# Cross-attention with four score banks and the logits of all head groups side by side

### What is the reference?

```python
# x, ctx: (16, 128, 128); 16 heads of 8 features; frac: (16, 128)
def xattn(q_in, ctx, frac):                       # cross-attention, once
    Q, K, V = heads(q_in @ Wq.T + bq), heads(ctx @ Wk.T + bk), heads(ctx @ Wv.T + bv)
    logits = einsum('bhqd,bhkd->bhqk', Q, K) * 8 ** -0.5
    D = clip(frac[:, None, :] - frac[:, :, None], -0.2, 0.2)
    bias = alpha_pos * maximum(D, 0) + alpha_neg * minimum(D, 0)      # per head
    probs = softmax(gamma * logits + delta * bias, axis=-1)
    return merge(probs @ V) @ Wo.T + bo

x = x + tanh(g_xattn) * xattn(layernorm(x), ctx, frac)
z = layernorm(x)
for i in range(6):                                # local attention (window 32, 16 heads of 64) and GEGLU
    z = attn_layer(shift_tokens(z), ...) + z
    z = ffn_layer(shift_tokens(z), ...) + z
return x + tanh(g_ffn) * z
```

### What does the change do?

The four head groups' scores get four banks: the two of before, the bank of transposes in and the second projection bank. The input transposes and the output projection share one bank, and the values of even and odd batches go to the same bank. The bias of groups 0 and 1 is put ahead of the logits, the logits of all four groups follow one another, and the bias of groups 2 and 3 comes later in the slot. The orders of ScalarE and VectorE in a slot of cross-attention are changed with it, and its loop is written out. The orders in the layers' slots are changed in some places, among them those of the last slot (front_on false). Layer orders that move nothing else are cut here.

```diff
-        x_pv_ps = [proj_ps[1], pv_ps]
+        x_pv_ps = [pv_ps[:, 0:128], pv_ps[:, 0:128]]
+        x_s_ps = [s_ps[:, 0], s_ps[:, 1], tr_ps[:], proj_ps[1][:]]
+        x_in_ps, x_y_ps = y_ps[:, 0:256], y_ps[:, 256:384]
...
# TensorE
             def x_inputs(T, par):
                 pe.wait_ge(ctx_ld[par], (T - par) * 8 + 16)
                 pe.wait_ge(xin_ready, T + 1)
-                pe.transpose(tr_ps[:, 0:128], x_in[:, par], ident[:])
-                pe.transpose(tr_ps[:, 128:256], c_in[:, par], ident[:]).then_inc(xt_full, 1)
+                if after(T, 4):
+                    pe.wait_ge(xy_ready, T - 3)
+                pe.transpose(x_in_ps[:, 0:128], x_in[:, par], ident[:])
+                pe.transpose(x_in_ps[:, 128:256], c_in[:, par], ident[:]).then_inc(xt_full, 1)
...
-            def x_scores(T, par, g):
...
-                x_bias(T, par, g, True)
...
-                x_logits(T, par, g, False).then_inc(s_full, 1)
-                x_logits(T, par, g + 1, True)
-                x_bias(T, par, g + 1, False).then_inc(s_full, 1)
+            def x_scores_front(T, par):
+
+                pe.wait_ge(d_split, T + 1)
+                for g in range(2):
+                    if not after(T, 1):
+                        pe.wait_ge(diag_ready, g + 1)
+                    else:
+                        pe.wait_ge(masked, T * 4 + (g - 3))
+                    x_bias(T, par, g, True)
+
+            def x_scores_logits(T, par):
+                pe.wait_ge(xk_ready, T + 1)
+                if after(T, 1):
+                    pe.wait_ge(masked, T * 4)
+                for g in range(NG):
+                    mm = x_logits(T, par, g, g >= 2)
+                    if g < 2:
+                        mm.then_inc(s_full, 1)
+
+            def x_scores_back(T, par):
+                for g in range(2, NG):
+                    if not after(T, 1):
+                        pe.wait_ge(diag_ready, g + 1)
+                    x_bias(T, par, g, False).then_inc(s_full, 1)
 
             def x_values(T, par, g):
 
                 pe.wait_ge(pt_evac, T * 4 + (g + 1))
                 if g == 0:
                     pe.wait_ge(xv_ready, T + 1)
-                    if after(T, 2):
-                        pe.wait_ge(xo_evac, T - 1)
+                    if after(T, 1):
+                        pe.wait_ge(xo_evac, T)
...
             def x_slot(T, par, first=False, second=False, front_on=True):
                 if front_on:
                     x_inputs(T + 1, 1 - par)
-                x_scores(T, par, 0)
+                x_scores_front(T, par)
+                x_scores_logits(T, par)
                 if not first:
                     x_p_transpose(T - 1, 2)
                     x_values(T - 1, 1 - par, 1)
                 if not first and not second:
-                    x_out_project(T - 2)
-                if front_on:
-                    x_project(T + 1)
+                    x_out_project(T - 2, T + 2 if front_on else NB)
                 if not first:
                     x_p_transpose(T - 1, 3)
-                x_scores(T, par, 2)
-                if not first:
                     x_values(T - 1, 1 - par, 2)
+                x_scores_back(T, par)
                 x_p_transpose(T, 0)
                 if not first:
                     x_values(T - 1, 1 - par, 3)
+                if front_on:
+                    x_project(T + 1)
                 x_p_transpose(T, 1)
                 x_values(T, par, 0)
...
-            with pe.Fori(1, NB // 2 - 1) as pair:
+            for pair in range(1, NB // 2 - 1):
                 x_slot(pair * 2, 0)
                 x_slot(pair * 2 + 1, 1)
...
# TensorE, a layer's slot
-                    scores(T, par, 1)
-                    if front_on:
-                        project(T + 1, 2)
                     if not front_on:
                         f_transpose(0, tr_ps)
-                    if front_on:
+                    scores(T, par, 1)
+                    if front_on:
+                        project(T + 1, 2)
                         project(T + 1, 3)
...
# ScalarE, a slot of cross-attention
                 x_exps(T, 1)
+                x_p_out(T, 0)
                 if front_on:
                     x_qk_out(T + 1, 1 - par)
-                x_p_out(T, 0)
-                x_exps(T, 2)
                 x_p_out(T, 1)
                 if not first:
                     x_att_out(T - 1, 1 - par)
+                x_exps(T, 2)
                 x_exps(T, 3)
...
# VectorE, a slot of cross-attention
                 x_mask(T, par, 0)
+                if front_on and not last_front:
+                    x_normalise(T + 2, par)
                 if not first:
                     x_sums_inverse(T - 1, 3)
                 x_minima(T, 0)
...
                 x_minima(T, 1)
-                if front_on:
-                    x_clip(T + 1, 1 - par)
-                if front_on and not last_front:
-                    x_normalise(T + 2, par)
                 x_sums_inverse(T, 0)
-                if front_on:
-                    x_signs(T + 1, 1 - par)
...
+                x_mask(T, par, 2)
+                x_sums_inverse(T, 1)
+                if front_on:
+                    x_clip(T + 1, 1 - par)
+                x_minima(T, 2)
+                if front_on:
+                    x_signs(T + 1, 1 - par)
+                    x_value_out(T + 1, 1 - par)
+                x_mask(T, par, 3)
+                x_gate_bias(T)
...
-                x_sums_inverse(T, 1)
-                x_mask(T, par, 2)
-                x_gate_bias(T)
-                x_minima(T, 2)
-                x_mask(T, par, 3)
-                if front_on:
-                    x_value_out(T + 1, 1 - par)
-                x_sums_inverse(T, 2)
                 x_minima(T, 3)
...
+                x_sums_inverse(T, 2)
...
# VectorE, a layer's slot
-                    if not front_on:
-                        dve.wait_ge(ld_w, L * 16 + 16)
-                        w_round(0, L + 1)
...
                     mask(T, 0)
                     row_maxima(T, 0)
                     if front_on:
                         times_cos(T + 1, 0, L - 1)
+                    if not front_on:
+                        dve.wait_ge(ld_w, L * 16 + 16)
+                        w_round(0, L + 1)
...
                     mask(T, 1)
                     if front_on:
                         times_cos(T + 1, 2, L - 1)
+                    if not front_on:
+                        w_round(2, L + 1)
...
-                    normalise(T, 0)
-                    if not front_on:
-                        w_round(2, L + 1)
```

More of the change, by code:

```diff
@@ L566, in x_bias @@
                 hi, lo = flat(pos_hi[:, GH * g:GH * g + GH]), pos_lo[g]
-                pe.matmul(s_ps[:, g % 2, :], d_hi[:, par], hi, start=first, stop=False)
-                pe.matmul(s_ps[:, g % 2, :], d_hi[:, par], lo, start=False, stop=False)
-                return pe.matmul(s_ps[:, g % 2, :], d_lo[:, par], hi, start=False, stop=not first)
+                pe.matmul(x_s_ps[g], d_hi[:, par], hi, start=first, stop=False)
+                pe.matmul(x_s_ps[g], d_hi[:, par], lo, start=False, stop=False)
@@ L571, in x_logits @@
+                return pe.matmul(x_s_ps[g], d_lo[:, par], hi, start=False, stop=not first)
             def x_logits(T, par, g, first):
                 rows = slice(32 * g, 32 * g + 32)
-                return pe.matmul(s_ps[:, g % 2, :], xq[rows, par, :], flat(xk_bd[rows, par]), start=first, stop=not first)
-            def x_scores(T, par, g):
[L577 to L582, removed]
-                x_bias(T, par, g, True)
[L584 to L587, removed]
-                x_logits(T, par, g, False).then_inc(s_full, 1)
-                x_logits(T, par, g + 1, True)
-                x_bias(T, par, g + 1, False).then_inc(s_full, 1)
+                return pe.matmul(x_s_ps[g], xq[rows, par, :], flat(xk_bd[rows, par]), start=first, stop=not first)
@@ L596, in x_values, with x_out_project @@
                     pe.wait_ge(xv_ready, T + 1)
-                    if after(T, 2):
-                        pe.wait_ge(xo_evac, T - 1)
+                    if after(T, 1):
+                        pe.wait_ge(xo_evac, T)
                 for j in range(GH):
-                    mm = pe.matmul(x_pv_ps[par][32 * j:32 * j + 32, 0:NT], xv[:, par, g, j, :], p_T[:, g % 2, j, :],
+                    mm = pe.matmul(x_pv_ps[par][32 * j:32 * j + 32, :], xv[:, par, g, j, :], p_T[:, g % 2, j, :],
                                    start=(g == 0), stop=(g == NG - 1))
                 mm.then_inc(pv_full, 1)
-            def x_out_project(T):
+            def x_out_project(T, inputs):
                 pe.wait_ge(xo_evac, T + 1)
+                pe.wait_ge(xt_evac, inputs)
                 if after(T, 1):
                     pe.wait_ge(xy_ready, T)
-                pe.matmul(y_ps[:, 0:128], x_att_T[:], xw_T[:, 3], start=True, stop=True).then_inc(xy_full, 1)
```

(102 more changed lines are left out.)

### What does the profiler show before the change?

The page is one execution under the profiler, slowest core; times in us unless marked ns, Lnnn a source line. Parts: engine busy times, 40 slices in busy tenths (PEclk is TensorE's granted clock), DMA queues, the critical chain, the costliest instruction groups (busy, mean ns, idle before and its releaser), DMA issues.

```text
span 1833.3 us, 84182 instructions
## 1 busy us (share of the span) xinstructions
PE 1696.9 (93%) x33392; PEld 1360.7 (74%) x33392; DVE 1486.4 (81%) x3486; ACT 1424.8 (78%) x3893; POOL 1325.0 (72%) x1226
## 2 busy tenths in 40 slices
PE   5899789999899998999998999998999998999997
PEld 3455468887778887788886788886788877788876
DVE  6788789998489997599995799984889984889974
ACT  4688668888678887688886688886788886788875
POOL 4455578888388887488885688884788883888873
PEclk9899889999999999999999999999999999999999
DMA  5000021111122121211111212111211111221111
GB/s 134 6 6 4 1 81 43 48 44 41 28 78 50 39 51 31 72 48 47 39 45 37 71 43 53 39 40 29 84 43 45 47 41 27 79 50 40 40 41 52
DMA packets 85099, 84.28 MB, mean 46 GB/s; under 512 B 42704, under 2 KB 57642, under 8 KB 83882
## 3 DMA queue, kind: packets, MB, share of 16 engines
q1 hardware_dynamic: 84906, 81.57, 17.3%
HBM read 22.56 MB, written 1.05 MB: 13 GB/s over the span
## 4 chain that ended last, share of the span: by engine, by line
PE 74%; issue 8%; POOL 6%; DVE 5%; ACT 4%; DMA 2%; SPq 1%; POOLq 0%; DVEq 0%; ACTq 0%
PE tr_ps L478 9%; PE y_ps L537 9%; PE proj_ps L468 9%; PE s_ps L489 8%; PE pv_ps L519 8%; PE proj_ps L470 7%; PE proj_ps L469 7%; PE pv_ps L505 4%; PE y_ps L529 4%; PE s_ps L707 3%; POOL p_sb L1552 2%; DMA zs<-z 2%; PE proj_ps L693 1%; PE tr_ps L452 1%; PE proj_ps L694 1%
## 5 line engine op out<-in xcount | busy, mean ns | idle before, releaser
L1528 POOL TENSOR_TENSOR qk<-by_cos,by_sin 128x512 f32<-128x512 f32 x388 | 498.0, 1283 | 182.7 <-DVE by_sin L1115 181.6
L1535 POOL TENSOR_TENSOR qk<-qk,inv_norm 128x512 f32<-128x512 f32 x388 | 405.0, 1045 | 80.8 <-ACT inv_norm L830 67.5
L1115 DVE TENSOR_TENSOR by_cos<-proj_ps,tab 128x512 f32<-128x512 f32 x364 | 251.5, 691 | 61.3 <-ACT square L824 56.3
L824 ACT ACTIVATE square<-proj_ps 128x512 f32<-128x512 f32 x364 | 217.4, 597 | 79.4 <-PE proj_ps L470 70.2
L468 PE MATMUL proj_ps<-w_hi,x_hi 128*128 128x512 f32 x546 | 260.8, 478 | 4.0 <-POOL x_lo L1522 2.1
L1127 DVE TENSOR_REDUCE sumsq<-square 128x8 f32<-128x512 f32 x388 | 262.1, 675 | 0.0
L478 PE MATMUL tr_ps<-ident,qk 128*128 128x128 f32 x1544 | 235.0, 275 | 14.2 <-POOL qk L1535 12.2
L1115 DVE TENSOR_TENSOR by_sin<-proj_ps,tab 128x512 f32<-128x512 f32 x364 | 243.9, 670 | 0.0
L478 PEld LDWEIGHTS tr_ps<-ident,qk 128*128 128x128 f32 x1544 | 189.5, 142 | 60.3 <-POOL qk L1535 19.1
L469 PE MATMUL proj_ps<-w_lo,x_hi 128*128 128x512 f32 x546 | 218.2, 400 | 0.5 <-issue 0.5
L470 PE MATMUL proj_ps<-w_hi,x_lo 128*128 128x512 f32 x546 | 218.7, 401 | 0.0
(11 more groups left out here) (171 smaller groups left out, 3957.8 us busy)
## 6 DMA issues: line engine op xcount, KB each, us to landing
arena<-v SPq DMA_DIRECT2D x388, 130.0 KB
w_raw<-in_L_ffn_Wqkv SPq DMA_DIRECT2D x7, 1536.0 KB, 6.8
wo<-in_L_ffn_Wo SPq DMA_DIRECT2D x7, 512.0 KB, 4.1
zs<-z SPq DMA_DIRECT2D x96, 32.0 KB
zs<-z SPq DMA_DIRECT2D x96, 31.8 KB
w_raw<-in_L_ffn_W SPq DMA_DIRECT2D x7, 341.0 KB, 6.3
c_in<-in_ctx SPq DMA_DIRECT2D x16, 64.0 KB, 1.8
xn<-in_fside_BxS SPq DMA_DIRECT2D x1, 1024.0 KB, 5.7
```

What stands on the lines that cost most here:

```text
L824: act.activation(square[:, c % 2, :], ps[QK_AT[c] % 2][:], ACT.Square).then_inc(squared, 1)
L1115: return dve.tensor_tensor(dst[:, c % 2, :].rearrange("p (h d) -> p h d", d=DH), ps, tb, ALU.mult)
L1528: pool.tensor_tensor(heads(qk[:, c, :]), heads(by_cos[:, c % 2, :]), heads(by_sin[:, c % 2, :])[:, :, ::-1, :], ALU.add).then_inc(qk_added, 1)
L1535: pool.tensor_tensor(ap, ap, inv_norm[:, c, :].unsqueeze(2).to_broadcast([128, 8, DH]), ALU.mult).then_inc(qk_ready, 1)
```

### How long did it take before?

| | before |
| --- | --- |
| median of 3 runs | 1825.24 us (1823.9 to 1828.32) |
| the profiled execution's own time | 1835.04 us |
| its span in the profile | 1833.3 us |
| busy over the span: TensorE / VectorE / ScalarE / GpSimd | 93% / 81% / 78% / 72% |
| two slots of cross-attention, 80.23 to 101.89 us | 21.66 us, granted clock 1.00 |
| a stretch of 27.30 us in a layer, from 300.00: TensorE / VectorE / ScalarE / GpSimd busy | 27.02 / 25.39 / 23.52 / 23.35 us |
| TensorE's share of the chain that ended last | 74% |

### What happened to the run time?

The edit cost 0.8% of the run time.

| | before | after |
| --- | --- | --- |
| median of 13 runs each | 1828.37 us | 1844.31 us (1840.42 to 1846.91) |
| ratio to before | | 1.008, 95% interval 1.0064 to 1.0097 |
| span of the profiled execution | 1833.3 us | 1839.1 us |
| a slot of cross-attention, first mask to first mask | 10.83 us | 12.21 us |
| shortest of the first five layers, VectorE's weight cast to the next one | 262.5 us | 261.1 us |

The kernel grew by 15.9 us. Two things of opposite sign are in it: the slots of cross-attention became 1.38 us longer, and the layers took less time.

What follows compares the result with a forecast made beforehand. A ring through several engines, closed by TensorE's program order, was taken to bound cross-attention: 1.6 us more per slot, 22 over 14 slots. With 7 less at layer ends, 1825 + 22 - 7 = 1840 us, 8 times in 10 between 1822 and 1853.

Steps and rivals of the forecast that it cites:

- 22 us more in cross-attention: Cross-attention: each slot 1.6 us longer net, over 14 slots, 22 us more.
- 7 less in the layers: Layers' ends: 1.2 us less counted at each of six, 7 us less in all.
- one ring: Cross-attention slot: one chain from logits through masks, exponentials, scaling, transposes and values to the next logits sets the time.
- the copy of probabilities and the evacuation: Cross-attention: group 0's values wait for the previous batch's evacuation, behind the second probability copy; 0.60 and 0.26 us.
- 0.2 for handovers: Cross-attention ring: an estimated 0.2 us per slot for handovers, added to the copy and the evacuation.
- 0.5 of slack: Cross-attention ring: the copy's present wait for TensorE, 0.50 us, set against the added waits.
- The second group's bias: Cross-attention, TensorE: a second group's bias now stands ahead of the logits, adding 0.7 us per slot.
- The normalisation: Cross-attention: the normalisation moves between the first mask and its minima, adding 0.34 us per slot.
- The layers: Layers' ends: last weight rounding goes forward, feed-forward transpose goes ahead of scores; 1.2 us six times, 7 us less.
- TensorE's saving: Cross-attention: four side-by-side logits replace two pairs, so TensorE sheds about 1.1 us per slot but does not alone set the end.
- The strongest other outcome: Cross-attention waits hide, slots fall to ScalarE's 9.6 us, layer ends give 7: 1801 us; faster by over 0.3% had 0.14.

### Why the forecast of 1840 us held, and which of its terms did not

**The direction was right, and the sum came out near, in part by luck.** Forecast were 22 us more in cross-attention and 7 less in the layers, 1840 us in all; measured were 1844.31. With cross-attention changed and the layers' orders left as they were, the kernel took 1851.97 us, 23.1 more than the kernel before beside it; the layers' orders then give 7.7 us back. Both figures are loose, since those five executions took 1842.82 to 1856.54 us. In the traces the layers' first weight cast came 17.9 us later with cross-attention alone changed (255.4 against 237.5 us).

**The main cause is the order of the slot, not the four score banks and not the busy time of an engine.** A slot of cross-attention grew from 10.83 to 12.21 us, by 1.38 us, while TensorE's busy time per slot fell by about 0.6 us. The logits of the next batch stand behind the values and the bias in TensorE's order, and more was put ahead of them. With four pieces of order moved (the projections early again, the evacuation of the values early, the second group's bias behind the logits, the normalisation behind the second minima), and with the four banks and the four logits side by side kept, the slot was 10.80 us and the kernel took 1822.6 us. Having the slots of cross-attention in a loop again changed nothing (1845.2 us). Fourteen times 1.38 would be 19 us, but the first slots were long before too (14.48 and 16.47 us for two of them): from the first mask of the first batch to that of the last, the traces show 173.2 us before and 190.5 with cross-attention alone changed, 17.3 more. What lies between this and the 23.1 of the medians was not separated; the execution that left this trace had a granted clock of 0.985 and took 1842.82 us, the other four had 0.976 to 0.979.

**The step that failed: one ring.** The prediction had one chain of waits, in which the values of a batch wait for the evacuation of the batch before. It charged the copy of probabilities and the evacuation, 0.86 us and 0.2 for handovers less 0.5 of slack, to a single ring through the values' shared bank. There are two paths of equal length. The change also moved the next batch's projections behind the values of group 3, and ScalarE's copies of them and GpSimd's keys hang on them. GpSimd's remainder of the difference, which the bias needs, comes behind the keys in GpSimd's order. In the changed kernel's trace the remainder ends at 155.46 us and the bias begins at 155.51. The prediction did not count this path at all. With the evacuation alone put ahead, TensorE's wait of 0.95 us moved to the remainder (0.89 us) and the slot stayed at 12.21 us; with the projections alone put ahead TensorE's wait of 0.95 us for the evacuation stood there again, and the time was 1848.88 us, no lower than 1844.31; with both the slot fell to 11.55 us and the time to 1830.19 us. The two together are worth 0.66 us, where the prediction's net for its one path was 0.56: the size was close for the wrong reason, and the remedy that follows from it, one move in ScalarE's order, would not have worked.

**The second group's bias: right.** Counted were 0.7 us. In the changed kernel the bias of two groups took 1.60 us until the logits, against 0.90 for one before. From the first bias matmul to the first mask the slot took 2.15 us before, 2.81 in the changed kernel and 2.11 with the second group's bias behind the logits again.

**The normalisation: too large.** Counted were 0.34 us, its own time. From the first mask to the first exponential the changed kernel took 2.08 us and the kernel before, which has the normalisation later, 2.05: the move cost 0.03 us. Taken out from between, it gave 0.1 us where both paths were cleared (2.08 to 1.97 us) and 0.2 where only the evacuation was early (2.08 to 1.88). Bias and normalisation together gave 0.75 us where both paths were cleared (11.55 to 10.80).

**The sum of one slot.** The slot grew by 0.66 us from bias to mask, by 0.03 from mask to exponential and by 0.69 on the way round to the next bias, 1.38 in all. Forecast were 0.7, 0.34 and 0.56, 1.6 in all. The normalisation, counted too large, so made up for the way round, counted too small.

**The layers: near in size by the medians, the mechanism open.** Counted were 7 us, 1.2 for each of six layers' ends, where VectorE's weight rounding and some scores were to leave the chain that ended last; 7.7 were measured, with the looseness said above. Only one end had been read. In the kernel before, the rounding stands on that chain at five ends of six, with 0.91 to 1.22 us. In the changed kernel it has left the chain at five ends, but there GpSimd's two weight remainders came onto it, 5.5 us ahead of the centring of the second half of the scores, which the prediction didn't see; at the fourth end the rounding stayed, with 2.22 us. In the kernel with the slot of 10.80 us and the same layer orders, the rounding stands on the chain at four ends of six, with 2.05 to 2.70 us. So that the layers gain because the rounding leaves the chain is not shown, and no run moved one piece of the layers' orders alone.

**TensorE's saving: about half the size, and off the path.** The prediction had TensorE shed 1.1 us per slot; its busy time fell by 0.6 (20.82 to 19.67 us in two slots). The logits themselves did nearly what was forecast, 1.07 us per slot (157.11 to 158.18) against two pairs of 1.05 (155.45 to 156.50 for one), but the rest of TensorE's busy time grew by nearly 0.5 us per slot, and what in it grew was not followed up. The prediction also said that the four logits side by side would not set the end, and that held even where the orders were put right: TensorE's busy time of two slots fell from 20.82 to 19.49 us, and the slot from 10.83 to 10.80. The strongest other outcome, slots falling to ScalarE's 9.6 us and 1801 us in all, did not come: slots took 12.21 us, and in them no engine is full.

The Trainium skill, PSUM — Partial Sum Buffer, section Engine vs sequencer instructions, states that matmuls start and complete in program order. The trace agrees: the transposes of the next batch's inputs, which need no values, started at 155.20 us, behind the values at 154.85 that had waited 0.95 us for the evacuation.

### What carries over to other kernels?

Where a loop is held by a ring through several engines, ask first where in each engine's order the next turn's first instruction stands, and add up all that was put ahead of it; busy time saved beside it is worth nothing. Look for a second path that ends within a tenth of a microsecond of the first one: taking away one of two equal paths shows no gain, and is no proof that it was harmless. Giving two turns' results one bank, and moving an early producer such as a projection to the end of a slot, can both lengthen such a ring without adding any work.

### What was not expected of the hardware?

A VectorE operation can take as long as a GpSimd operation beside it. VectorE's operation that writes w_hi from the clipped difference took 0.21 us in the changed kernel, where GpSimd had just ended its scaling, and 1.07 us with projections and evacuation early, where it started at 134.14 us, 0.05 behind GpSimd's keys (134.09 to 135.13), and ended at 135.21. GpSimd's remainder then waited 0.16 us for it, and TensorE's bias for the remainder, so that this lies on the ring. The Trainium skill, SBUF — State Buffer, section Who interferes with whom, says that VectorE in a mode that uses both of its port pairs and GpSimd exclude each other for a whole instruction; the trace agrees with that, with 1.07 us against 0.21.

TensorE's clock fell to its lower level, 1.2 GHz, in the middle of some slots once the slots held waits. In the changed kernel one slot took 13.57 us (158.32 to 171.89) instead of 12.21. Two stretches of it (length, then busy us and count of TensorE, its weight loads, VectorE, ScalarE and GpSimd, then granted clock, DMA share and GB/s):

```profile
162.20:165.60 3.40, 3.40 (x14) 2.40 (x16) 2.36 (x10) 1.96 (x10) 1.98 (x2) 0.50 0.02 5
158.60:162.00 3.40, 2.05 (x26) 1.13 (x23) 3.40 (x13) 2.20 (x10) 1.04 (x1) 1.00 0.00 0
```

In the first stretch the clock was 0.50; from 158.60 to 162.00 us, at full clock, TensorE had been busy 2.05 us. The slot was 1.36 us longer than its neighbours. With the projections alone put early it happened in every regular slot of the profiled execution (mean clock 0.87), with the evacuation alone put early in six, and with cross-attention as changed and the layers' orders of before in none, at the same 12.21 us. So such slots can cost more than their waits, but that the waits bring the fall on is not shown.
